# Four-layer graph network: fourth tile normalised on GpSimd, one bias product of 33 rows, opening reordered

**Trace summary.** The page is one execution under the profiler, slowest core; times in us unless marked ns, Lnnn a source line. Parts: engine busy times, 40 slices in busy tenths (PEclk is TensorE's granted clock), DMA queues, the critical chain, the costliest instruction groups (busy, mean ns, idle before and its releaser), DMA issues.

```text
span 350.3 us, 8406 instructions; the slowest of 8 cores (349.3 to 350.4 us)
## 1 busy us (share of the span) xinstructions
PE 340.1 (97%) x3498; PEld 291.4 (83%) x3498; DVE 256.9 (73%) x586; ACT 168.6 (48%) x291; POOL 132.4 (38%) x170
## 2 busy tenths in 40 slices
PE   7999999999999999999999999999999999999994
PEld 6787889877988797897889879889889888888884
DVE  3688999998258444158969988966789888694395
ACT  4545664495148460591260373443543243765373
POOL 5410891840064100001101632333179464573871
PEclk9999999999999999999999999999999999999999
DMA  6840791000074750000000000160000000000102
GB/s 157 212 158 2 204 322 62 4 3 2 0 169 67 223 185 0 0 2 2 0 3 2 3 0 2 26 179 2 0 2 0 2 2 1 2 2 25 60 11 92
DMA packets 8389, 19.16 MB, mean 55 GB/s; under 512 B 1824, under 2 KB 4768, under 8 KB 8352
## 3 DMA queue, kind: packets, MB, share of 16 engines
q1 hardware_dynamic: 8208, 18.56, 19.0%
q10 hardware_dynamic: 144, 0.07, 0.1%
HBM read 17.05 MB, written 1.57 MB: 53 GB/s over the span
## 4 chain that ended last, share of the span: by engine, by line
PE 78%; DVE 7%; DMA 5%; ACT 4%; issue 2%; POOL 2%; SPq 1%; DVEq 0%; POOLq 0%
PE banks L68 57%; DMA x<-in_x 5%; PE banks L1179 3%; PE banks L2777 3%; PE banks L1196 3%; PE banks L2008 2%; PE banks L1171 2%; PE banks L2033 2%; PE banks L2695 2%; PE banks L2707 1%; DVE l_vX L855 1%; PE banks L1980 1%; PE banks L1229 1%; ACT l_h L2310 1%; ACT xa L2344 1%
## 5 line engine op out<-in xcount | busy, mean ns | idle before, releaser
L68 PE MATMUL banks<-w_hi,hT_hi 128*128 128x384 f32 x132 | 46.3, 351 | 0.0
L68 PE MATMUL banks<-w_hi,hT_lo 128*128 128x384 f32 x132 | 44.3, 336 | 0.0
L68 PE MATMUL banks<-w_lo,hT_hi 128*128 128x384 f32 x132 | 44.2, 335 | 0.0
L68 PE MATMUL banks<-hT_hi,w_hi 128*128 128x512 f32 x90 | 36.4, 405 | 0.6 <-DVE hT_lo L807 0.6
L68 PE MATMUL banks<-hT_hi,w_lo 128*128 128x512 f32 x90 | 35.2, 392 | 0.0
L68 PE MATMUL banks<-hT_lo,w_hi 128*128 128x512 f32 x90 | 35.1, 390 | 0.0
L68 PE MATMUL banks<-w_hi,l_hT_hi 128*128 128x384 f32 x96 | 33.4, 348 | 0.0
L68 PE MATMUL banks<-w_hi,l_hT_lo 128*128 128x384 f32 x96 | 32.2, 335 | 0.0
L68 PE MATMUL banks<-w_lo,l_hT_hi 128*128 128x384 f32 x96 | 32.1, 335 | 0.0
L354 POOL TENSOR_TENSOR l_s_d<-l_s_b,l_mx 128x768 f32<-128x768 f32 x16 | 23.4, 1472 | 21.8 <-DVE l_mx L840 20.8
L1625 POOL TENSOR_TENSOR l_c_root<-l_c_mv,l_half 128x2 f32<-128x2 f32 x8 | 5.6, 695 | 62.2 <-DVE l_c_mv L1826 62.2
(11 more groups left out here) (277 smaller groups left out, 870.4 us busy)
## 6 DMA issues: line engine op xcount, KB each, us to landing
out_x<-x SPq DMA_DIRECT2D x7, 192.0 KB, 2.2
w_raw<-in_L_gnn_Wq SPq DMA_DIRECT2D x2, 576.0 KB, 4.7
w_raw<-in_L_gnn_Wk SPq DMA_DIRECT2D x2, 576.0 KB, 7.1
w_raw<-in_L_gnn_W_left SPq DMA_DIRECT2D x2, 576.0 KB, 6.8
w_raw<-in_L_gnn_W_right SPq DMA_DIRECT2D x2, 576.0 KB, 7.9
w_raw<-in_L_gnn_W_lin SPq DMA_DIRECT2D x2, 576.0 KB, 10.0
w_raw<-in_L_gnn_Wl SPq DMA_DIRECT2D x2, 576.0 KB, 6.3
w_raw<-in_L_gnn_Wr SPq DMA_DIRECT2D x2, 576.0 KB, 8.2
```

The source lines that it names most:

```text
L68: last = nc.tensor.matmul(out, lhs[a](c), rhs[b](c), start=(m == 0), stop=(m == n - 1))
```

**Timings so far.**

- median of 3 runs: 353.17 us (352.71 to 353.96)
- profiled execution, time: 352.42 us
- its span on the slowest core: 350.4 us (cores 349.3 to 350.4)
- granted TensorE clock, mean of the cores: 0.997 to 1.000 of full speed
- TensorE busy: 340.1 us, 97%
- VectorE busy: 256.9 us, 73%
- ScalarE busy: 168.6 us, 48%
- GpSimd busy: 132.4 us, 38%
- two bias products of one row, L1154 and L1155: 0.43 and 0.33 us, starts at 67.87 and 68.15 us

**Task.**

```python
h = jnp.maximum(_layernorm(x, axis=-1), 0.0)      # x: (128, 64, 384) float32
q = (h @ Wq.T).reshape(B, N, 12, 32)
k = (h @ Wk.T).reshape(B, N, 12, 32)
v = (h @ Wv.T + bv).reshape(B, N, 12, 32)
a = jnp.einsum('bnhd,bmhd->bhnm', q, k) * SCALE + adj[:, None, :, :]
a = softmax(a)                                     # rows that are all zero are masked
o = jnp.einsum('bhnm,bmhd->bnhd', a, v).reshape(B, N, 384)
x = x + o @ Wo.T + bo
h = jnp.maximum(_layernorm(x, axis=-1), 0.0)      # input of the second layer
```

**Modification.** The value weights' chunk 1 is split on ScalarE (before: GpSimd), chunk 2's low part is taken earlier on VectorE, and TensorE takes chunks 1 and 2 of tile 0 around the transposes of tile 1. The third tile's variance moves ahead of the first low part of tile 1. The query weights are split in two column parts. ScalarE splits the output weights before the first key eviction. VectorE computes the second group's shift right after its statistics, ahead of the values of tile 1. The bias of values (1, 2) is added by one product of 33 rows, of which row 0 holds the high part, row 32 the low part, and the others meet zeros. The fourth tile at the layer's end is normalised on GpSimd.

```diff
# GpSimd
+            nc.gpsimd.memset(ones[:], 0.0).then_inc(ones_set, 1)
+            pool.wait_ge(ones_set, 1)
+            nc.gpsimd.memset(ones[0:1, :], 1.0).then_inc(ones_set, 1)
+            pool.wait_ge(ones_set, 2)
+            nc.gpsimd.memset(ones[LO_ROW:LO_ROW + 1, :], 1.0).then_inc(ones_set, 1)
...
-            value_hi(1)
             value_hi(2)
             first_roots(2)
             first_roots(3)
             pool.wait_ge(w_in[0], 16)
-            nc.gpsimd.tensor_copy(w_hi[:, 0], raw[:, 0]).then_inc(query_hi_set, 1)
+            for part in range(PARTS):
+                cols = query_cols(part)
+                nc.gpsimd.tensor_copy(w_hi[:, 0, :, cols], raw[:, 0, :, cols]).then_inc(pool_hi_set, 1)
...
+        def own_normalise(t):
+            pool.wait_ge(nbias_set, 2 + singles + 1)
+            pool.wait_ge(hT_done, hT_count(1, TILES))
+            nc.gpsimd.tensor_scalar(h[:, t, :], x[:, 0, t, :], rstd[:, t:t + 1], nbias[:, t:t + 1],
+                                    ALU.mult, ALU.add).then_inc(ones_set, 1)
+            pool.wait_ge(ones_set, 4)
+            pool.wait_ge(h_set, 2 * TILES + t)
+            nc.gpsimd.tensor_scalar(h[:, t, :], h[:, t, :], 0.0, None, ALU.max).then_inc(h_set, 1)
...
             roots(2)
+            own_normalise(3)
# ScalarE
+                if t == 0:
+                    value_hi(1)
             weights((1,))
...
             queries(0, 0)
+            weights((3,))
             keys(0, 0)
             queries(0, 1)
-            weights((3,))
             normalise(1)
# VectorE
             row_sums(2)
             sums_of_2 = step.n
+            value_lo(2)
+            first_variances(2, sums_of_2)
             first_lo(1, 0)
-            first_variances(2, sums_of_2)
             first_lo(1, 1)
-            value_lo(2)
             row_sums(3)
             first_variances(3, step.n)
             first_lo(2, 0)
             first_lo(2, 1)
+            query_lo(0)
             first_lo(3, 0)
             first_lo(3, 1)
-            weights((0,))
+            query_lo(1)
             weights((1,))
             dve.wait_ge(shared["bv_in"], 16)
             values(0, 0)
             statistics(1)
+            shifts(1)
             values(0, 1)
-            shifts(1)
             values(0, 2)
...
             values(1, 3)
-            own_normalise(3)
             for t in range(TILES):
                 hT_parts(2, t)
# TensorE
-            nc.tensor.matmul(out, ones_r[:], bv_hi[:], start=True, stop=False)
-            nc.tensor.matmul(out, ones_r[:], bv_lo[:], start=False, stop=False)
+            nc.tensor.matmul(out, ones_r[:], bv_parts[:], start=True, stop=False)
...
             first_values(0, 0)
+            first_values(0, 1)
             first_transposes(1)
-            first_values(0, 1)
+            first_values(0, 2)
             first_values(1, 0)
             first_values(1, 1)
-            first_values(0, 2)
             first_transposes(2)
```

More of the change, by code:

```diff
@@ L104, in attention_phase @@
     w_hi, w_lo, raw, ident = shared["w_hi"], shared["w_lo"], shared["raw"], shared["ident"]
-    n_w = 3 if proj else 0
+    n_w = 3 + PARTS - 1 if proj else 0
     hT_hi, hT_lo = shared["hT"]
@@ L161, in attention_phase @@
     mn = sb("mn", [P, TILES, HEADS]) if proj else None
[L162 to L165, removed]
+    LO_ROW = 32
+    ones = sb("ones", [LO_ROW + 1, P]) if proj else None
+    ones_r = sb("ones_r", [LO_ROW + 1, P], F32R) if proj else None
+    bv_parts = sb("bv_parts", [LO_ROW + 1, D], F32R) if proj else None
     most = sb("most", [P, 2, HEADS])
@@ L180, in hT_count, with query_cols @@
         return PARTS * n if proj and i == 0 else i * TILES + n + (TILES if proj else 0)
+    def query_cols(part):
+        return slice(0, P) if part == 0 else slice(P, D)
     def first_chunks(part):
@@ L226, in attention_phase @@
     v_lo_set = sem("v_lo_set") if proj else None
-    v_last_lo_set = sem("v_last_lo_set") if proj else None
-    query_hi_set = sem("query_hi_set") if proj else None
+    v_first_lo_set = sem("v_first_lo_set") if proj else None
+    pool_hi_set = sem("pool_hi_set") if proj else None
     zeroed = sem("zeroed")
@@ L299, in _ @@
             sp.wait_ge(v_lo_set, KC - 1)
-            sp.wait_ge(v_last_lo_set, 1)
+            sp.wait_ge(v_first_lo_set, 1)
             sp.wait_ge(w_lo_set, n_w)
@@ L376, in value_lo @@
             nc.gpsimd.tensor_tensor(w_lo[:, 2, c], raw[:, 2, c], w_hi[:, 2, c].bitcast(F32), ALU.subtract)\
-              .then_inc(v_lo_set, 1)
+              .then_inc(v_first_lo_set, 1)
         def value_hi(c):
             pool.wait_ge(shared["v_in"][c], 16)
-            nc.gpsimd.tensor_copy(w_hi[:, 2, c], raw[:, 2, c]).then_inc(v_hi_set, 1)
+            nc.gpsimd.tensor_copy(w_hi[:, 2, c], raw[:, 2, c]).then_inc(pool_hi_set, 1)
         def blocks(sides=range(2)):
@@ L392, in _ @@
         if proj:
-            nc.gpsimd.memset(ones[:], 1.0).then_inc(ones_set, 1)
+            nc.gpsimd.memset(ones[:], 0.0).then_inc(ones_set, 1)
[3 more added lines that the diff above has]
+            nc.gpsimd.memset(ones[LO_ROW:LO_ROW + 1, :], 1.0).then_inc(ones_set, 1)
+            pool.wait_ge(ones_set, 3)
             blocks((0,))
@@ L402, in _ @@
             pool.wait_ge(w_in[0], 16)
-            nc.gpsimd.tensor_copy(w_hi[:, 0], raw[:, 0]).then_inc(query_hi_set, 1)
-            pool.wait_ge(query_hi_set, 1)
+            for part in range(PARTS):
+                cols = query_cols(part)
+                nc.gpsimd.tensor_copy(w_hi[:, 0, :, cols], raw[:, 0, :, cols]).then_inc(pool_hi_set, 1)
+            pool.wait_ge(pool_hi_set, PARTS + 1)
             blocks((1,))
@@ L593, in value_bias @@
         def value_bias():
-            act.wait_ge(ones_set, 1)
+            act.wait_ge(ones_set, 3)
             nc.scalar.activation(ones_r[:], ones[:], ACT.Copy).then_inc(ones_r_set, 1)
             act.wait_ge(shared["bv_in"], 16)
-            nc.scalar.activation(bv_hi[:], bv[0:1, :], ACT.Copy).then_inc(bv_hi_set, 1)
+            nc.scalar.activation(bv_parts[:], bv[0:LO_ROW + 1, :], ACT.Copy).then_inc(bv_hi_set, 1)
         def first_turn():
@@ L740, in weights, with query_lo @@
             for s in slots:
[L741 to L744, removed]
+                dve.wait_ge(w_hi_set, (0, 1, 0, 2)[s])
                 nc.vector.tensor_tensor(w_lo[:, s], raw[:, s], w_hi[:, s].bitcast(F32), ALU.subtract)\
                   .then_inc(w_lo_set, 1)
+        def query_lo(part):
+            dve.wait_ge(pool_hi_set, part + 2)
+            cols = query_cols(part)
+            nc.vector.tensor_tensor(w_lo[:, 0, :, cols], raw[:, 0, :, cols], w_hi[:, 0, :, cols].bitcast(F32), ALU.subtract)\
+              .then_inc(w_lo_set, 1)
         def next_weight(s):
@@ L754, in value_lo @@
         def value_lo(c):
-            dve.wait_ge(v_hi_set, c + 1)
+            if c == KC - 1:
+                dve.wait_ge(pool_hi_set, 1)
+            else:
+                dve.wait_ge(v_hi_set, c + 1)
             nc.vector.tensor_tensor(w_lo[:, 2, c], raw[:, 2, c], w_hi[:, 2, c].bitcast(F32), ALU.subtract)\
-              .then_inc(v_last_lo_set if c == KC - 1 else v_lo_set, 1)
+              .then_inc(v_lo_set, 1)
         def statistics(i):
@@ L862, in value_bias @@
             dve.wait_ge(bv_hi_set, 1)
[L863 to L872, removed]
+            row = slice(LO_ROW, LO_ROW + 1)
+            nc.vector.tensor_tensor(bv_parts[row, :], bv[row, :], bv_parts[row, :].bitcast(F32), ALU.subtract)\
+              .then_inc(bv_lo_set, 1)
         def row_output(i, t):
@@ L1138, in first_values @@
             pe.wait_ge(hT_set, PARTS * t + min(c, 1) + 1)
-            if c < KC - 1:
-                pe.wait_ge(v_lo_set, c + 1)
+            if c:
+                pe.wait_ge(v_lo_set, c)
             else:
-                pe.wait_ge(v_last_lo_set, 1)
+                pe.wait_ge(v_first_lo_set, 1)
             for x, y in ((0, 0), (0, 1), (1, 0)):
@@ L1422, in _ @@
             queries(0, 0)
-            pe.wait_ge(w_lo_set, 2)
+            pe.wait_ge(w_lo_set, PARTS + 1)
             keys(0, 0)
```

**After the run.** The kernel now needs 0.57% more time.

| | before | after |
|---|---|---|
| median of 17 runs each, us | 353.17 (352.40 to 355.10) | 355.11 (354.03 to 356.38) |
| ratio to before, 95% interval | | 1.0057 (1.0046 to 1.0068) |
| span of the profiled execution, slowest core, us | 350.4 | 353.1 |
| spans of the eight cores, us | 349.3 to 350.4 | 350.2 to 353.1 |

The change costs 1.9 us at the median, and the cores no longer end together: their spans lie 2.9 us apart, before 1.1 us. On the page of the slowest core (core 6) TensorE's busy time has hardly changed, 340.8 us against 340.1; what has grown is waiting.

The account below looks back on a forecast made before the run. The prediction took TensorE (97% busy) to bound the kernel, so only its waits count. It summed 353.17 + 0.4 - 0.1 to about 353.5 us, range 352.4 to 354.5 with 8 chances in 10.

Parts of the forecast that it names:

- The idle time: Second group's shift: VectorE idle from about 23.15 to 24.35 us for the root; low parts end about 31.45 instead of 30.27.
- the first scores would start only 0.3 to 0.5 us later: Second group: tile 2's transposes start 0.65 us later, scores 0.3 to 0.5 later, cancelling the opening's gain.
- 0.3 us of waiting behind the transposes: After tile 2's transposes: about 0.3 us of waiting for the last key eviction was claimed to be now hidden.
- Its 0.5 us: Layer end: GpSimd's relu on the fourth tile takes 0.5 us, judged by its cast, ending near 77.5 us, in time.
- a gain of 0.1: Layer end: VectorE drops 0.48 and 0.36 us of normalising, but the low part needs ScalarE's high part; gain 0.1 us.
- the 0.6 us forecast: Opening: query products start near 17.1 instead of 17.71 us, 0.6 us earlier, a gain lost at a later gate.
- said to save nothing: Layer end: one bias product of about 0.3 us goes, but TensorE waits 0.58 us for VectorE's low parts at 79.37.
- 0.4 for the first term: Up to the first scores: the 0.4 us added in the forecast's sum, for scores starting 0.3 to 0.5 us later.
- The rival named in the forecast: Low parts come in time, so the opening's 0.6 us and the end's 0.2 stay: 352.4 us; no separate chance given.

Follow-up runs that it names:

- the first four experiments: Changed kernel with shift put back, fourth tile back on VectorE, or both; kernel before with shift alone moved: 353.85, 353.87, 352.73, 355.51 us.

**Why the prediction was wrong.**

**The main cause.** The kernel became 0.57% slower because two of its parts cost more than the others gave. The larger one is that the shift of the second group's rows was moved ahead of the values of tile 1. VectorE then has nothing to do while GpSimd computes the root, and idles 1.19 or 1.20 us on every core; the low parts that the transposes ahead of the first scores need come 1.15 us later. Alone in the kernel before, these two swapped calls cost 0.41% (0.22 to 0.60), 1.45 us; with the calls put back in the changed kernel, the time was 353.85 us against 353.82 for the kernel before. The other part is the fourth tile's normalising on GpSimd: with that alone put back on VectorE the changed kernel took 353.87 us, and with both put back 352.73.

The two do not simply add. Alone in the kernel before, the normalising cost only 0.11% (-0.01 to 0.23), and 0.41 and 0.11 less the 0.27 that the rest gains are 0.25, not 0.57%. Two things in the traces go that way: a delay in the fourth layer that came with the whole change and not with the normalising alone (below), and that with the shift ahead the first scores hang on the load on every core, so that an earlier opening can give nothing. The intervals are too wide to say that this is all.

**The idle time was predicted rightly.** The forecast read 1.2 us from the root's row and a delay of the low parts by some 1.2 us. Measured: 1.20 us of idle time, and 9.81 instead of 8.66 us from statistics to low parts, 1.15 more. The forecast had the transposes of tile 2 at 31.45 us for a load that lands at 20.59; core 5 of the changed kernel had its load at 20.59 and these transposes at 31.48.

**What it does to the end was not.** The forecast said that the first scores would start only 0.3 to 0.5 us later, since TensorE had slack. It took the landing of the next rows' load, 20.59 us, from the one core of the page, as if all had it. The step fails there: that load lands core by core at a different time, and the time measured is that of the slowest core. In the kernel before, statistics started at 19.28 to 20.89 us, and scores at 30.63 to 31.74, set by TensorE on seven cores of eight. The extra 1.16 us (the shortest distance from the start of the statistics to the first scores was 10.55 us, then 11.71) put all eight cores on the path of the load. The latest core's first scores went from 31.74 to 32.67, 0.93 us. A smaller miss lies in the same step: the forecast let 0.3 us of waiting behind the transposes be hidden, and the distance from them to the scores fell from 0.95 to 0.81 us only.

Nor is 20.9 us the latest landing. In the six other kernels traced, the latest core began its statistics at 21.7 to 22.2 us in the four on one chip and at 20.95 and 21.13 in the two on another. By this path alone no core can lose more than 1.16 us; the two swapped calls cost 1.45 us (0.8 to 2.1), and what goes beyond the path, if anything, is not shown.

**TensorE's clock takes part.** In the profiled execution of the changed kernel the slowest core (core 6) waited 2.31 us for the low parts, and its granted clock was 0.57 of full speed in the 4 us behind. From its first scores to the transposes of the exponentials it took 36.41 us, the other seven 35.35 to 35.38: 1.03 us more. Two stretches of that core's time, start and end, with the clock ahead of the last two numbers:

```profile
28.00:32.00 4.00, 1.70 (x9) 1.11 (x8) 3.67 (x7) 1.71 (x4) 0.00 (x0) 1.00 0.00 0
32.00:36.00 4.00, 4.00 (x106) 3.41 (x106) 2.48 (x4) 0.87 (x2) 0.00 (x0) 0.57 0.02 4
```

In 12 of the 17 runs of the changed kernel the slowest core had a mean granted clock of 0.994 or 0.995 and a span of 353.1 to 354.4 us; in the other five it had 0.998 or more and 352.1 to 352.9. In the kernel before, in the rounds of the first four experiments, the slowest core had such a mean or a lower one in 18 of 33 runs, so it is not the change alone that brings them. Where in an execution the clock fell is known for the traced ones only: three traced cores of other kernels with a mean of 0.994 had it at 8 to 16 us, in the opening. How much of the 1.94 us is the clock's is therefore open.

**The relu on GpSimd was mis-sized.** Its 0.5 us was taken from GpSimd's cast of as many elements; it measured 1.18 us on every core. So the fourth tile's transposes wait 0.72 or 0.73 us, and the next layer's first product comes 4.16 us after the first transposes instead of 3.55: 0.61 us lost where the forecast had a gain of 0.1. With a multiply and add in place of the maximum, which leaves that tile's relu out, the operation took 0.66 us and the distance was 3.66. The Trainium skill, page "GPSIMD Engine Reference", section "3.1 Elementwise — side-by-side cycle accounting", has a best case of 1.8 cycles per element at 1.2 GHz; for 384 elements that is an estimate of 0.58 us. The traced multiply and add (0.66 us) is near it, the maximum (1.18 us) is twice as long.

**The opening gained less than the 0.6 us forecast.** The forecast had the query products start 0.6 us earlier. They start at 17.18 us on the average of the 40 core timelines with the new opening (five kernels) and at 17.25 on the 24 without it (three kernels), and the transposes of the second group's tile 0 at 27.43 and 27.62: a gain of 0.1 to 0.2 us. Single cores lie up to 2.2 us apart, so even that is hardly clear of their spread. The forecast summed the waits of one core as if each had come back in full.

**The bias product was said to save nothing, and saved 0.17 us.** The way from the exponentials' transposes to the next rows' first transposes fell from 8.75 to 8.58 us in each kernel with one product of 33 rows. No later wait took it back: from the first scores to the next layer's first product the kernel with the shift and the fourth tile put back took 47.49 us on the average, the kernel before 47.64. With the shift and the fourth tile both put back, so with opening and bias product alone, the kernel took 352.73 us, 0.27% less than before (0.12 to 0.42). 0.17 us and the 0.1 to 0.2 of the opening lie at the lower edge of that; what gives the rest was not traced.

**A term that was missing.** In the changed kernel VectorE's first score addition of the fourth layer, where no line was changed, starts 3.02 us after the end of its preceding work, in the kernel before 2.66 us. Core 2 of the kernel before, then of the changed one:

```profile
303.46 0.96 DVE L834 TENSOR_TENSOR l_s_b<-banks,l_score_bias 128x768 f32<-128x768 f32 x1 [2.66 <-PE banks L1171]
```

```profile
305.70 0.96 DVE L864 TENSOR_TENSOR l_s_b<-banks,l_score_bias 128x768 f32<-128x768 f32 x1 [3.02 <-PE banks L1193]
```

The products that it adds to started 1.38 us ahead of it in the kernel before (302.08) and 1.76 us in the changed one (303.94), so VectorE alone is late. TensorE's transposes that need its low parts some 3 us further on waited 0.20 us before and 0.57 us in the changed kernel, on the slowest core of each. The mean of the eight cores' time from the next layer's first product to the end went from 271.11 to 271.45 us, 0.34 more.

**The sum.** The slowest core's span was 350.4 us in the one profiled execution and 353.1 in the other. Of these 2.7 us, 0.91 had come by the first scores (31.74, then 32.65); 1.53 came from there to the next layer's first product (47.63, then 49.16), of which 1.03 are the clock's and 0.5 stand on the undisturbed cores too; and 0.26 came behind it (271.03, then 271.29). The forecast had 0.4 for the first term, a gain of 0.1 for the second and nothing for the third. The medians differ by less, 1.94 us.

The rival named in the forecast, that the low parts would come in time and the kernel take 352.4 us, fell: six cores of the changed kernel waited 0.57 to 2.31 us for them.

**What to carry to other kernels.**

Before an engine's independent work is moved behind a short dependent operation, ask what covered the wait of that operation; here it was one tile's eviction of 1.46 us over a root of 1.01. Read a path that hangs on a load on all cores and in several executions, since the slowest core sets the time, and the slack of one core is not the slack of the kernel. Take the price of an operation on GpSimd from a row with the same operation and operands, not from one with the same size.

**What the runs showed of the hardware that was not expected.**

- GpSimd, 128x384 float32: 0.66 or 0.67 us for multiply and add with per-row operands, in place or not, and 1.18 us in place for the maximum with an immediate zero, the latter the same in 24 core timelines of three kernels.
- VectorE started one instruction of the fourth layer 0.35 us later in two kernels (all 16 cores), and in six others not. The two are the changed kernel and the one with the shift put back. With the latter's GpSimd maximum replaced by a multiply and add, and two VectorE instructions put in 225 us earlier, the delay was gone; the normalising moved alone in the kernel before, which takes two VectorE instructions out, did not bring it. The traces also hold DMA packets that load instructions. In the two kernels with the delay such a packet of DMA queue 14 starts 0.64 to 0.93 us behind the start of the late instruction on all 16 cores; with the normalising moved alone it starts 1.03 to 1.34 us behind, without a delay; in the five others the last one lies 8 us ahead and the next 3 us or more behind. So where the loads fall moved with the edits, and a late instruction was seen only close to one. The Trainium skill, page "Runtime: NRT & Kernel Launch", section "Instruction fetch mechanics", has an engine's instructions refilled in blocks of 256 while it executes, at a cost that is mostly hidden. Whether such a block's border makes this delay no run here shows, and the cause stays open.
- On core 6 of the changed kernel TensorE's granted clock fell after its wait of 2.31 us (the two stretches above). At 0.57 of full speed on the average of 4 us it stood at the lower of its levels (1.2 of 2.4 GHz) for most of them. With the shift alone moved in the kernel before, core 1 waited 2.37 us and took 35.37 us from the first scores to the exponentials' transposes, as undisturbed cores do, so a wait of that length does not always bring it.
